# A fused sparse gate, attention and expert kernel on one core: layer norms without a scaling pass, gate rows as broadcast passes, other orders of loads and rotary steps

### Which function is being tuned?

```python
# 16 x 64 tokens = 2 halves of 512; width 2048
x = x + xattn(_layernorm(x), ctx_4096, ...)      # top-38-of-64 mask over ctx picks one of two gates per element
x = x + attn(_layernorm(x), wq, wk, wv, wo)      # 32 query heads, 8 K/V heads, rotary q and k, causal softmax
x = x + ffn(_layernorm(x), gate_w, base_w, base_b, lora_A, lora_B)

def _layernorm(x, axis=-1, eps=1e-05):
    m = jnp.mean(x, axis=axis, keepdims=True)
    v = jnp.var(x, axis=axis, keepdims=True)
    return (x - m) / jnp.sqrt(v + eps)

# attn: q = x @ wq; k = x @ wk; v = x @ wv; rotary q, k; softmax(q k^T / 8 + mask) v; out @ wo
# ffn:  top 2 of 8 of softmax'd gate logits weigh rank-16 adapters
result = jnp.einsum('bsd,od->bso', x, base_w) + base_b
low = jnp.einsum('bsd,erd->ebsr', x, lora_A)
lora_out = jnp.einsum('ebsr,eor,bse->bso', low, lora_B, w_full)
result = result + 2.0 * lora_out
```

### What was edited?

1. The layer norms beside the matmuls no longer multiply the centred x by 1/std. It goes rounded to the matmuls as it is, and 1/std (`Rs`, and `Rs2` for the last one) enters behind them: in the rotary tables and V's eviction of half 1, in the gate logits, and in a new pass of each `f` eviction. The order of the plan changes with it.
2. Their x is loaded in four pieces with a chunk between them, in place of one load of 4 MB.
3. The weights of chunks 3 to 5 are asked for ahead of the 4 MB load of half 1's x, in place of behind it; chunk 3 within the second part.
4. GpSimd does K's rotary steps of half 0 one projection later, behind the next projection's weights.
5. VectorE's gate rows become two broadcast tensor_tensor passes over a block of rows in place of one tensor_scalar per row, and in the second part ScalarE gets 6, 8, 10 and 10 of the 16 rows of a batch where it had 4, 6, 8 and 8. One matmul of the tables and the square root move one chunk ahead, one `centre_vector` and one `lo_vector` later.

```diff
@@ -83,7 +83,8 @@
-LN_PLAN = " s0 - s1 - s2 - s3 - - t0 c0 c1 c2 c3 c4 - q0 - q1 - q2 - q3 - - t1 - v - n0 n1 n2 n3 n4"
+LN_PLAN = " x0 - x1 - x2 - x3 - s0 - s1 - s2 - s3 - - t0 c0 - c1 - c2 - c3 c4 q0 - q1 - q2 - q3 - n0 t1 n1 v n2 r n3 - n4"
 EXPERTS_PLAN = "l0 l1 l2 l3 - l4 - u - k - - x - w - w1 - r - r1"
@@ -106,9 +107,9 @@
         return [("idle", 0, 0) if s == "-" else (job, i, s) for s in plan.split()]
     lay(0, P_WO[0] - 1, [("gate", 0, s) for s in range(36)])
-    for i, load in enumerate(("- - load - - - - -", "- load - - - - -", "- - - - - - load - - - - - -")):
+    for i, empty in enumerate(("- -", "", "- - - - - -")):
         first = (P_WO[0], P_WO[1], P_OF["l", 0, 0])[i]
-        lay(first, P_END[i], steps("ln", i, load + LN_PLAN) + (steps("experts", i - 1, EXPERTS_PLAN) if i else []))
+        lay(first, P_END[i], steps("ln", i, empty + LN_PLAN) + (steps("experts", i - 1, EXPERTS_PLAN) if i else []))
     return at
@@ -933,7 +935,7 @@
     tables = sem("tables")
     cosr, sinr = Mn, R1
-    ROWS_A = [4, 6] + [8] * 6
+    ROWS_A = [6, 8, 10, 10] + [8] * 4
     PARTS = [2, 2, 2, 4]
     N_ADDS = [sum(PARTS[:q]) for q in range(5)]
@@ -953,22 +955,27 @@
             e.activation(u[:, t, C * (b % 2):C * (b % 2) + C], M8[:, b, t, :], ACT.Identity, scale=Dm[:, b, t:t + 1],
                          bias=A2[:, b, t:t + 1]).then_inc(row_gates, 1)
-    def gate_rows_vector(e, g, rows_):
-        u = gate_buffer(g)
+    def gate_rows_vector(e, g, b, t0, t1_):
+        u = gate_buffer(g)[:, t0:t1_, C * (b % 2):C * (b % 2) + C]
         gate_buffer_free(e, g)
-        for b, t in rows_:
-            e.tensor_scalar(u[:, t, C * (b % 2):C * (b % 2) + C], M8[:, b, t, :], Dm[:, b, t:t + 1], A2[:, b, t:t + 1],
-                            ALU.mult, ALU.add).then_inc(row_gates_v, 1)
+        dm, a2 = (x_[:, b, t0:t1_].rearrange("p (t a) -> p t a", a=1).to_broadcast([128, t1_ - t0, C]) for x_ in (Dm, A2))
+        e.tensor_tensor(u, M8[:, b, t0:t1_, :], dm, ALU.mult).then_inc(row_gates_v, 1)
+        e.wait_ge(row_gates_v, row_steps(e, g, b, t0) + 1)
+        e.tensor_tensor(u, u, a2, ALU.add).then_inc(row_gates_v, 1)
+    def row_steps(e, g, b, t0):
+        if g < 4:
+            return 2 * b
+        return 16 + 8 * (g - 4) + 4 * (b % 2) + (2 if t0 > ROWS_A[g] else 0)
     def rows_scalar_has(g):
         return [(b, t) for b in (2 * g, 2 * g + 1) for t in range(ROWS_A[g])]
-    def rows_vector_has(g):
-        return [(b, t) for b in (2 * g, 2 * g + 1) for t in range(ROWS_A[g], NT)]
     def gates_ready(e, g):
         e.wait_ge(row_gates, 2 * sum(ROWS_A[:g + 1]))
-        e.wait_ge(row_gates_v, 2 * sum(NT - n for n in ROWS_A[:g + 1]))
+        e.wait_ge(row_gates_v, 4 * (g + 1) if g < 4 else 16 + 8 * (g - 3))
     def part(x, q, c, n):
@@ -1001,19 +1008,22 @@
     def pairs_vector(e):
         e.wait_ge(gates, 1)
         for q in range(4):
-            gate_rows_vector(e, q, rows_vector_has(q))
+            for b in (2 * q, 2 * q + 1):
+                gate_rows_vector(e, q, b, ROWS_A[q], NT)
             if q >= 2:
                 lo_vector(e, q - 2, 0, 1)
             for c in range(PARTS[q]):
                 times_x_vector(e, q, c)
-            if q >= 1:
+            if 1 <= q < 3:
                 centre_vector(e, q - 1, 0, 1)
             for c in range(PARTS[q]):
                 add_x_vector(e, q, c)
-        lo_vector(e, 2, 0, 1)
+        centre_vector(e, 2, 0, 1)
         for c in range(5):
             if c < 4:
                 centre_vector(e, 3, c, 4)
+            if c == 0:
+                lo_vector(e, 2, 0, 1)
             if c > 0:
                 lo_vector(e, 3, c - 1, 4)
         squares = [pair(AF0, 1), sq2[:, :, :], sq3[:, :, :]]
@@ -1058,9 +1068,9 @@
         e.wait_ge(gates, 1)
         gate_rows_scalar(e, 0, rows_scalar_has(0))
         gate_rows_scalar(e, 1, rows_scalar_has(1))
-        gate_rows_scalar(e, 2, rows_scalar_has(2)[:8])
+        gate_rows_scalar(e, 2, rows_scalar_has(2)[:6])
         mean_scalar(e, 0)
-        gate_rows_scalar(e, 2, rows_scalar_has(2)[8:])
+        gate_rows_scalar(e, 2, rows_scalar_has(2)[6:])
         hi_scalar(e, 0, 0, 1)
         squares_scalar(e, 0, sq0[:, :, :])
         mean_scalar(e, 1)
@@ -1097,7 +1107,7 @@
     def pairs_sync(e):
         e.wait_ge(gates, 1)
-        for n in range(3):
+        for n in range(4):
             weights_sync(e, n)
         for q in range(4):
             if q < 3:
@@ -1171,21 +1181,15 @@
         if r:
             e.wait_ge(roped, r)
         e.stream_shuffle(qs[:, :], bank[:, :], swap).then_inc(q_swap, 1)
-        if PROJ[p][1]:
-            e.tensor_tensor(by8(t1[:, :]), by8(bank[:, :]), cosb, ALU.mult).then_inc(bank_out, 1)
-        else:
-            e.wait_ge(tables, 1)
-            e.tensor_tensor(t1[:, :], bank[:, :], cosr[:, :], ALU.mult).then_inc(bank_out, 1)
+        e.wait_ge(tables, PROJ[p][1] + 1)
+        e.tensor_tensor(t1[:, :], bank[:, :], cosr[:, :], ALU.mult).then_inc(bank_out, 1)
     def rope_gpsimd(e, p):
         kind, h, i, _ = PROJ[p]
         r = rope_no(p)
         e.wait_ge(q_swap, r + 1)
-        if h:
-            e.tensor_tensor(by8(qs[:, :]), by8(qs[:, :]), sinb, ALU.mult).then_inc(q_sin, 1)
-        else:
-            e.wait_ge(tables, 1)
-            e.tensor_tensor(qs[:, :], qs[:, :], sinr[:, :], ALU.mult).then_inc(q_sin, 1)
+        e.wait_ge(tables, h + 1)
+        e.tensor_tensor(qs[:, :], qs[:, :], sinr[:, :], ALU.mult).then_inc(q_sin, 1)
         e.wait_ge(bank_out, p + 1)
         e.wait_ge(q_sin, r + 1)
         if kind == "q" and h == 0 and i == 0:
@@ -1204,10 +1208,8 @@
         _, h, j, _ = PROJ[p]
         e.wait_ge(group, CH0[p + 1])
         sb_free(e, 20 * h + j)
-        if h:
-            e.tensor_copy(SB[j % 2][:, :], PA[p % 3][:, :]).then_inc(bank_out, 1)
-        else:
-            e.tensor_tensor(SB[j % 2][:, :], PA[p % 3][:, :], Rs[:, :], ALU.mult).then_inc(bank_out, 1)
+        e.wait_ge(tables, h + 1)
+        e.tensor_tensor(SB[j % 2][:, :], PA[p % 3][:, :], Rs[:, :], ALU.mult).then_inc(bank_out, 1)
     def turn_v_tensor(e, h, j):
         e.wait_ge(bank_out, P_OF["v", h, j] + 1)
@@ -1335,23 +1337,21 @@
                                                       sem("e_weights"), sem("turn_e"))
     NE = 22
     low_hi, low_lo = sem("low_hi"), sem("low_lo")
-    def half2_rows(s, has):
+    scaled = sem("scaled")
+    def half2_scalar(e, s):
         g, k = 4 + s // 8, s % 8
-        return has(g)[4 * k:4 * k + 4] if g < 8 and k < 4 else []
-    def half2_scalar(e, s):
-        if s < 32:
-            gate_rows_scalar(e, 4 + s // 8, half2_rows(s, rows_scalar_has))
+        if s < 32 and k < 4:
+            gate_rows_scalar(e, g, rows_scalar_has(g)[4 * k:4 * k + 4])
     def half2_vector(e, s):
         g, k, c = 4 + s // 8, s % 8, s % 2
         if s >= 32:
             return
         if k < 4:
-            gate_rows_vector(e, g, half2_rows(s, rows_vector_has))
+            gate_rows_vector(e, g, 2 * g + k // 2, 8 + 4 * (k % 2), 12 + 4 * (k % 2))
         elif k < 6:
             gates_ready(e, g)
             e.tensor_tensor(upart(uh, c, 2), upart(uh, c, 2), part(XN[:, 1, :, :], g - 4, c, 2), ALU.mult).then_inc(gated, 1)
@@ -1366,21 +1366,24 @@
             e.wait_ge(x1b, 2 * q + 2)
             e.dma_start(pair(x1d[:, 1, :, :], q), pair(AF0, q)).then_inc(d_x1b, 16)
-    def ln_sync(e, i):
-        if i == 0:
-            e.wait_ge(d_x1b, 64)
-            e.wait_ge(group, CH0[P_WO[0]])
-            e.dma_start(XF0[:, :, :], x1d[:, 1, :, :]).then_inc(d_ln, 16)
-        if i == 1:
-            for s in range(2):
-                e.wait_ge(d_out[s], 16 * 8)
-            e.wait_ge(group, CH0[P_WO[1]])
-            e.dma_start(XF0[:, :, :], x2d[:, 0, :, :]).then_inc(d_ln, 16)
-        if i == 2:
-            for s in range(2):
-                e.wait_ge(d_out[s], 16 * 16)
-            e.wait_ge(bank_out, P_WO[1] + 16)
-            e.dma_start(AF1[:, :, :], x2d[:, 1, :, :]).then_inc(d_ln, 16)
+    def ln_sync(e, i, c):
+        if c == 0:
+            if i == 0:
+                e.wait_ge(d_x1b, 64)
+                e.wait_ge(group, CH0[P_WO[0]])
+            else:
+                for s in range(2):
+                    e.wait_ge(d_out[s], 16 * 8 * i)
+            if i == 1:
+                e.wait_ge(group, CH0[P_WO[1]])
+            if i == 2:
+                e.wait_ge(bank_out, P_WO[1] + 16)
+        source, x = (x1d[:, 1], x2d[:, 0], x2d[:, 1])[i], LN[i][0]
+        e.dma_start(x[:, 4 * c:4 * c + 4, :], source[:, 4 * c:4 * c + 4, :]).then_inc(d_ln, 16)
+    def rstd_of(i):
+        return Rs if i < 2 else Rs2
     def ln_vector(e, i, s):
         x, sq, hi, lo = LN[i]
@@ -1390,8 +1393,9 @@
         step, c = s[0], int(s[1:]) if s[1:].isdigit() else 0
         if step in "sq":
             if s == "s0":
-                e.wait_ge(roped, 20)
-                e.wait_ge(d_ln, 16 * (i + 1))
+                if i < 2:
+                    e.wait_ge(roped, 20 * (i + 1))
```

(60 more changed lines are left out.)

### Where does the old version spend its time?

One profiled execution on the slowest core, in us unless ns is written; L12 is line 12 of the kernel. 1 busy time (PEld: TensorE's weight loads), 2 busy tenths in 40 slices (PEclk: granted clock), 3 DMA queues, 4 the chain that ended last, 5 costly groups with the idle time before them and its releaser, 6 DMA issues. The chain is left out here.

```text
span 2398.2 us, 39081 instructions
## 1 busy us (share of the span) xinstructions
PE 2006.2 (84%) x15210; PEld 1640.8 (68%) x15210; DVE 1437.6 (60%) x2413; ACT 1006.1 (42%) x1990; POOL 937.9 (39%) x855
## 2 busy tenths in 40 slices
PE   4777788788870225699999999999999899989999
PEld 4666556667760225588877878888778687878887
DVE  6999898999997999654444640144446523730000
ACT  6777767677760134343222332232223322422221
POOL 1221111121110321555655555556545444544444
PEclk9999899999995568899999999999999999999999
DMA  9999777799950103452224434322244345334443
GB/s 366 372 355 329 266 276 260 264 327 316 331 211 27 70 14 106 131 151 80 80 80 168 152 114 131 95 80 80 80 150 137 106 123 206 130 114 131 137 137 120
DMA packets 148791, 407.68 MB, mean 170 GB/s; under 512 B 15232, under 2 KB 35968, under 8 KB 147968
## 3 DMA queue, kind: packets, MB, share of 16 engines
q1 hardware_dynamic: 148320, 403.55, 49.6%
q0 software_dynamic: 288, 1.64, 0.2%
HBM read 379.96 MB, written 25.17 MB: 169 GB/s over the span
## 5 line engine op out<-in xcount | busy, mean ns | idle before, releaser
L1148 POOL TENSOR_TENSOR t<-t,t 128x512 fp32r<-128x512 f32 (+1 forms) x488 | 659.7, 1363 | 708.7 <-ACT t L1141 708.1
L1691 PE MATMUL ps<-t,t 128*128 128x512 f32 x1856 | 741.6, 400 | 39.8 <-POOL t L1148 33.3
L1693 PE MATMUL ps<-t,t 128*128 128x512 f32 x1856 | 726.9, 392 | 0.0
L1692 PE MATMUL ps<-t,t 128*128 128x512 f32 x1856 | 726.5, 391 | 0.0
L1141 ACT ACTIVATE t<-t 128x512 fp32r<-128x512 f32 (+1 forms) x488 | 296.0, 608 | 733.0 <-PE ps L1693 497.1
L702 PE MATMUL ps<-t,t 128*128 128x128 bf16 (+1 forms) x6656 | 454.2, 224 | 165.8 <-DVE t L440 155.2
L702 PEld LDWEIGHTS ps<-t,t 128*128 128x128 bf16 x6656 | 403.7, 101 | 266.5 <-DVE t L440 216.8
L440 DVE TENSOR_SCALAR t<-t,t 128x1601 bf16<-128x1601 f32 x512 | 515.9, 1051 | 3.8 <-PE ps L702 0.5
L663 ACT ACTIVATE t<-t,t 128x1601 bf16<-128x1601 f32 x256 | 416.6, 1627 | 79.5 <-DVE t L596 77.1
L1691 PEld LDWEIGHTS ps<-t,t 128*128 128x128 f32 x1856 | 350.7, 189 | 121.2 <-POOL t L1148 38.7
L1693 PEld LDWEIGHTS ps<-t,t 128*128 128x128 f32 x1856 | 350.1, 189 | 74.5
(11 more groups left out here) (214 smaller groups left out, 1705.3 us busy)
## 6 DMA issues: line engine op xcount, KB each, us to landing
t<-ctxT SPq DMA_DIRECT2D x256, 800.5 KB, 6.0
t<-wqkv SPq DMA_DIRECT2D x192, 256.0 KB, 3.2
t<-wo SPq DMA_DIRECT2D x128, 256.0 KB, 4.5
t<-wb SPq DMA_DIRECT2D x128, 256.0 KB, 3.4
t<-xT SPq DMA_DIRECT2D x32, 256.0 KB, 6.8
t<-xT SPq DMA_DIRECT2D x2, 4096.0 KB, 12.2
t<-x1d SPq DMA_DIRECT2D x32, 256.0 KB, 4.8
x2d<-t SPq DMA_DIRECT2D x32, 256.0 KB, 2.0
```

The source lines that it names most:

```text
L1148: e.tensor_tensor(wlo[r][:, 0:nk, :], raw[r][:, 0:nk, :], wh[r][:, 0:nk, :].bitcast(F32), ALU.subtract).then_inc(w_lo, 1)
L1691: e.matmul(bank[:, :], wh[r][:, q, :], xl, start=(kt == 0), stop=False)
L1692: e.matmul(bank[:, :], wlo[r][:, q, :], xh, start=False, stop=False)
L1693: m = e.matmul(bank[:, :], wh[r][:, q, :], xh, start=False, stop=(c == NCH[p] - 1 and q == nk - 1))
```

### How long did it take before?

| | |
|---|---|
| median of three executions | 2403.1 us (2402.0 to 2408.56) |
| the profiled execution | 2400.2 us, span 2398.2 us |
| TensorE busy | 2006.2 us (84%) |
| VectorE busy | 1437.6 us (60%) |
| ScalarE busy | 1006.1 us (42%) |
| GpSimd busy | 937.9 us (39%) |
| granted clock of TensorE, mean | 0.943 |

### What happened to the run time?

New time over old: 0.9774, so faster.

The changed kernel takes 2350.16 us (median of four, 2347.9 to 2356.3) against 2405.77 us before (2402.0 to 2408.56): the ratio is 0.9774, with a 95% interval of 0.9749 to 0.9799. It is faster, by about 2.3%, and the forecast of 2353 us lies 3 us off. The gain between these medians is 55.6 us, where the forecast took off 50 us from 2403.1 us. The two traces are of executions of 2347.9 and 2400.2 us, and their spans differ by 52.1 us.

What follows compares the result with a forecast made beforehand. TensorE was taken to bound the kernel from the projections on, VectorE before them. 48 us of TensorE's waits and slow matmuls plus 6 us before the projections made 54, less 4 for new waits: 2353 us, range 2342 to 2372.

Steps and rivals of the forecast that it cites:

- the 14.3 us behind the 4 MB load: TensorE's wait while weights queue behind the 4 MB of x: three weight chunks ahead cover about 8 us.
- K's rotary step one projection later: TensorE's 10.4 us wait while GpSimd stands at K's first rotary step, making no weights: the move should clear 10 us.
- the layer norms would give 5 us at the first and 14 us at the gate logits: Four fewer VectorE scaling passes free ScalarE's copies: 5 us at first layer norm, about 14 of 15.8 at both gate logits.
- pieces of x would give 5 us at the second norm: x in four pieces lets weights pass at the second layer norm: about 5 us with small waits near it.
- slow matmuls behind six gaps: Matmuls right behind a gap last 0.63 us against 0.39 to 0.40: 1 us for each of six places, 6 us.
- the gate rows would give 6 us before the projections: VectorE's gate rows, 17 us, become two passes of about 9 us: 8 us less 1 to 2 for ScalarE, 6 us.
- new small waits would take 4 us: 4 us taken off: last-stage evictions' second VectorE pass, later rotary steps and evenly spread pieces could hold something up.
- a circle of waits in all 40 K and Q projections: Strongest counter-case: deferred rotary step and tables make VectorE hold the banks, some 2 us in each of 40, near 2430 us.

### Why was the prediction right?

**The main cause.** TensorE bounds the kernel from its first projection on, and the change took away waits of TensorE: the projections waited 33.3 us for weight residuals before and 9.4 us after, and the gate logits 15.8 us before and none after. The largest part is the scaling pass of the later layer norms. With that pass put back, and with it the order of steps that it had, the kernel took 2378.0 us, 1.2% or about 29 us more than the changed one, with waits of 7.6 and 10.8 us ahead of the two gate logits. With the order alone put back it took 2355.2 us, and those waits were 1.1 and 1.8 us. The 22.8 us between these two kernels are the pass and what hangs on it (29.7 us between their traces); the order is worth 1.1 us in the traces, and the intervals of the changed kernel and of the one with the order back overlap.

**The work was moved, not removed.** VectorE is busy for 1437.6 us before and 1431.2 us after. The twelve scaling passes of 128x2048 (32.4 us) went, and the evictions of the expert stage became two operations each, 22.1 and 37.5 us for 24.0 us before (groups of VectorE's instructions; before, then after):

```profile
L1415 DVE TENSOR_TENSOR t<-t,t 128x2048 f32<-128x2048 f32 x12 | 32.4, 2724 | 0.1
...
L1653 DVE SCALAR_TENSOR_TENSOR t<-ps,t,t 128x512 f32<-128x512 f32 x32 | 24.0, 750 | 253.4 <-PE ps L1693 253.4
```

```profile
L1666 DVE SCALAR_TENSOR_TENSOR t<-t,t,t 128x512 f32<-128x512 f32 x32 | 37.5, 1173 | 1.1
...
L1664 DVE TENSOR_TENSOR t<-ps,t 128x512 f32<-128x512 f32 x32 | 22.1, 690 | 233.9 <-PE ps L1706 233.9
```

The pass stood between the statistics of a norm and the matmuls that wait for its result, and held ScalarE's copies, with the weights behind them. The evictions stand where VectorE has 234 to 253 us of waiting for TensorE. What shows of them is 0.7 us at the last eviction: the sixteen `f` projections of half 1 start 11.6 us apart before and after.

**The forecast, step by step.**

- That the 14.3 us behind the 4 MB load would shrink by what three chunks of weights cover, 8 us: right, and rather more came. 1.7 us were left. Three chunks are 8.2 us of matmuls; in the rest are 2.7 us by which the matmuls of the first K projection ran slow, time that the weights had in which to come. With the load alone put back ahead of the weights the kernel took 2361.2 us, 0.5% more, and its trace was 10.0 us longer from the first projection on.
- That K's rotary step one projection later would clear 10 us: right. With it alone put back TensorE had one wait of 9.4 us, and the kernel took 2359.0 us, 0.4% more. But with the step moved, 6 us are given back in the next four projections. There ScalarE's gate rows of half 1 wait twice for VectorE, 9.9 and 5.3 us, and the weights stand behind them; before the change no gate row of ScalarE waited there.
- That the layer norms would give 5 us at the first and 14 us at the gate logits, slow matmuls not counted: the right places, somewhat too small. With the slow matmuls, for which the forecast had 1 us at each place, the steps in the trace were 8.3 us at the first norm, 10.8 us at the first gate logits with 1.2 us just ahead of them, and 9.0 us at the second.
- That pieces of x would give 5 us at the second norm: the step there was 5.4 us. 1.9 us of it are slow matmuls, which two traces of other kernels with x in pieces have at this place too. With one piece again the kernel took 2361.9 us, 0.5% or 13 us more: 6.6 us at that place and 3.8 at the last norm, which the forecast had left out; 1.6 us at the first norm may be chance.
- That slow matmuls behind six gaps would give 6 us back: too small. Summed over the starts in the timeline, they cost about 10.4 us before (1.4 to 2.5 at each of six gaps) and 2.7 us after, at one. The 2.7 us are those of one trace; with the order of the norm's steps put back it was 4.9 us, at two.
- That the gate rows would give 6 us before the projections: the step that failed. The stretch from the first gate row to the first projection was shorter by 2.5 to 4.2 us only. The sum had VectorE's rows at 17 us before and about 9 us after, 8 us less; the passes took 10.2 us, 7.1 us less, as it had scaled them by their elements from a pass of 1,024, and short ones cost more for each element (0.83 us for 640, 1.18 for 1,024). ScalarE, with more rows, was the later one for 0.8 us, as the forecast had it. And two things stood in the way that the sum had not. GpSimd's first weight residuals fall together with VectorE's adds: in five of the six traces with the broadcast rows the adds took 5.7 us for 2.5, and 1.9 us more passed up to the first projection. And in all but the changed kernel's trace VectorE waited another 1.5 to 1.7 us for ScalarE, which stands behind TensorE's sums of x; TensorE's clock in this stretch was 0.70 there and 0.77 in the changed kernel's trace. What is left of the 7.1 us is 4.4 us in the changed kernel's trace, where 4.2 were measured, and 2.9 us in the four traces that paid both, where 2.6 were. The first K projection then began with 2.7 us of slow matmuls, and before the change with none; that is not the rows' doing, as with them put back there were 2.3 us.
- That new small waits would take 4 us: too small. They took, or cost by slow matmuls, 6.0 us in K and V, 1.8 us at the start of half 1, 2.8 us at the experts' weights and about 1 us at the second `l`.
- That the later rotary step and the tables might make a circle of waits in all 40 K and Q projections, near 2430 us: this did not come. The Q projections start 13.5 us apart before and after.

By the steps between the two timelines, slow matmuls counted in, the terms were: 4.4 us before the projections (forecast 6), 23.3 at the weights and K's step (20), 8.3 at the first norm (6), 7.7 at the loads of the second and the last (6), 21.0 around the gate logits (16). That is 65 us for the 54 forecast, and the new waits took 12 us for the 4 forecast. What remains, 53 us, less 0.7 us for the longer last eviction, is the 52.1 us between the two spans. The total was right because both sides of it were too small by about as much, which is luck. These steps are those of one trace, of the changed kernel's fastest execution, which has fewer slow matmuls than any other trace of it or its variants.

What stays open: the change of the tables' matmul and square root by one chunk, and the 2.7 us wait at the experts' weights, which was there in all five traces with the new order of the norms' steps (2.4 to 2.9 us) and in neither with the old, were not tried by themselves. Nor is it shown why the first projection came to run slow.

### What carries over to other kernels?

Read a pass by what waits behind it, not by its length: the same 32 us of VectorE cost TensorE 23 to 30 us ahead of a result that the matmuls wait for, and the 36 us that took their place in the evictions cost nearly nothing. A scale per token can go behind a linear stage, and the norm's statistics then run beside the rounding of x. In one queue a large load is a wall: send the small transfers that the bottleneck needs within its time ahead of it, or cut it into pieces with the small ones between, and count the slow matmuls behind each gap that goes.

### What did the runs show of the hardware?

**TensorE's clock.** Busy and granted clock at the first projection: before (946 to 952 us) and in the changed kernel (942 to 948). The columns are busy us and instructions of each engine, granted clock, share of DMA and GB/s.

```profile
946.00:952.00 6.00, 5.49 (x24) 4.62 (x25) 5.90 (x7) 4.67 (x5) 0.00 (x0) 1.00 0.01 3
```

```profile
942.00:948.00 6.00, 5.93 (x14) 4.71 (x15) 5.91 (x6) 4.87 (x5) 0.00 (x0) 0.51 0.01 3
```

A clock of 0.51 is the lower level, 1.2 of 2.4 GHz, where a matmul of 512 columns starts every 0.43 us and not every 0.23. Before the change TensorE came to the projection from 6 us of sums and a wait of 3.7 us and was at full clock. In the changed kernel it came from four short bursts with gaps and a wait of 7.4 us, and was at half. The short bursts are not what makes the difference. With the gate rows put back it came from one long sum and a wait of 4.9 us, and was at half too (timeline of TensorE):

```profile
938.63 6.78 PE L1094 MATMUL ps<-t,t 128*128 128x128 f32 x32 [6.08 <-DVE t L996]
950.28 0.77 PE L1703 MATMUL ps<-t,t 128*128 128x512 f32 x1 [4.86 <-DVE t L1005]
950.84 0.63 PE L1704 MATMUL ps<-t,t 128*128 128x512 f32 x1
```

In the eight traces this wait was 3.7 us once, at full clock behind it, and 4.9 to 7.4 us seven times, at half each time. That the wait is the cause is not shown, as short waits elsewhere had either: behind one of 1.4 us in half 1's attention the matmuls ran slow by 1.7 us in one trace and at full clock in another. So a stage that is reached earlier can pay part of it back, here 2.7 us.

**VectorE and GpSimd in each other's way.** Four adds on VectorE took 2.50 us with the three residuals of GpSimd at 8.07 us, or 5.71 us with the residuals at 4.76 us, from one trace to the next with the same instructions there; the residuals alone take 1.3 us each. The Trainium skill, "SBUF — State Buffer", section "Who interferes with whom", says that a VectorE instruction with two SBUF inputs contends with a GpSimd instruction that reads SBUF, and that issue order decides which of them blocks. The traces agree that the two contend and that either engine may be the one that is held; when it is VectorE the first projection comes 1.9 us later here. What decided it they do not show: the adds started 0.2 us ahead of the residuals in the case where GpSimd was held, and 0.2 to 0.4 us ahead where VectorE was.

**A broadcast pass on VectorE** of 640 elements took 0.82 to 0.83 us, also with uint8 input. The Trainium skill, "VectorE: DVE Perf Modes", section "The TRN2 errata — SBUF-src ops pay a fixed extra latency per instruction", gives (N+151)/0.96 ns for an fp32 tensor_tensor, 0.82 us for 640 by an estimate from that page; the trace agrees, for the uint8 input too.
